# Bias rows of the second pair by TensorE, and the last quarter of the first feed-forward weights loaded later

### What is the reference?

```python
h = gelu(cond @ W0 + b0); h = gelu(h @ W1 + b1)
att = softmax(h @ W2 + b2)                              # (32, 8)
agg_w = einsum('bk,koi->boi', att, weight)              # one 64x64 matrix per batch row
agg_b = att @ bias_k                                    # one bias of 64 per batch row
y = einsum('boi,bih->boh', agg_w, x) + agg_b[:, :, None]
Q, K, V = y * q_bind, y * k_bind, y * v_bind            # 4 heads of 256
attn = where(causal, sigmoid(4 * scale * Q @ K^T), 0)
x = x + attn @ V
c = conv1d(x, w, groups=4, taps=9) + (cond @ c_weight^T + fside)[:, :, None]
gate = softmax of the 16 largest of (c @ Wq^T) @ keys^T, scattered to 64 experts
z = (c @ A^T) * gate                                    # 64 experts x rank 8
out = x + 2 * z @ B^T
```

### What was edited?

For the second pair the spread bias rows are made by two products on TensorE, behind the first `agg`, into the free last quarter of `ps_t`, and copied to `bias_bc[1]` by ScalarE; their DMA goes, and the counts of the waits on `bias_in` are adapted. The last quarter of `a_raw` is issued by ScalarE behind the second pair's `m_out`, ahead of the first two `b_raw` loads, in place of right behind quarters 1 and 2. Its rounding (`a_high(3)`) moves behind `x_high((1, 0))`.

```diff
@@ sync
             sp.wait_ge(bias_out, 16)
-            bias_first(1, 0)
             bias_first(0, 1)
@@ scalar
-            for i in range(1, PIECES):
+            for i in range(1, PIECES - 1):
                 a_load(i)
...
+            def bias_second_rows():
+
+                act.wait_ge(bias1_mm, 1)
+                nc.scalar.activation(bias_bc[1][:, :, 0, :], ps_t[:, 3 * P:4 * P].rearrange("p (b s) -> p b s", b=2),
+                                     ACT.Copy).then_inc(bias1_rdy, 1)
...
                 if a is not None:
                     m_out(a)
                 if is_first(a):
+                    bias_second_rows()
                     agg_out(0, 1)
...
                 if is_first(c):
+                    a_load(PIECES - 1)
                     b_load(0)
                     b_load(1)
                     a_high(2)
-                    a_high(3)
                     act.wait_ge(c_rdy, 2)
                     nc.scalar.activation(c_hi[:, 0:Q // 2], c_sb[:, 0:Q // 2], ACT.Copy).then_inc(c0hi_rdy, 1)
                     x_high((1, 0))
+                    a_high(3)
@@ vector, y_out
                 if is_first(pair):
                     dve.wait_ge(bias0_rdy, 1)
+                elif is_second(pair):
+                    dve.wait_ge(bias1_rdy, 1)
                 else:
-                    wait(dve, bias_in[par], pair[0] * 16 + 16 * par)
+                    wait(dve, bias_in[par], pair[0] * 16)
@@ vector, bias_mask
                 if j == 0 and not is_first(pair):
-                    wait(dve, bias_in[par], pair[0] * 16 + 16 * par)
+                    if is_second(pair):
+                        dve.wait_ge(bias1_rdy, 1)
+                    else:
+                        wait(dve, bias_in[par], pair[0] * 16)
@@ tensor
+            def bias_second():
+
+                pe.wait_ge(bias_sb_rdy, 1)
+                for b in range(2):
+                    last = nc.tensor.matmul(ps_t[:, 3 * P + b * S:3 * P + (b + 1) * S],
+                                            att_t[:, 2 + b:3 + b].to_broadcast([NK, P]),
+                                            pk[0:NK, ck["bias_k"]], start=True, stop=True)
+                last.then_inc(bias1_mm, 1)
...
                 if is_first(pair):
                     pe.wait_ge(bias_sb_rdy, 1)
+                    pe.wait_ge(bias1_rdy, 1)
...
                 if is_first(a):
                     agg(0, 0)
+                    bias_second()
                 if c is not None:
                     conv(c, 0, G)
```

More of the change, by code:

```diff
@@ L207, in adaln_attn_ffn_kernel @@
         bias0_rdy = sem("bias0_rdy")
+        bias1_mm = sem("bias1_mm")
+        bias1_rdy = sem("bias1_rdy")
         bias_mm = sem("bias_mm")
```

### Where does the old version spend its time?

One profiled execution on the slowest core, in us unless ns is written; L12 is line 12 of the kernel. 1 busy time (PEld: TensorE's weight loads), 2 busy tenths in 40 slices (PEclk: granted clock), 3 DMA queues, 4 the chain that ended last, 5 costly groups with the idle time before them and its releaser, 6 DMA issues.

```text
span 350.6 us, 8072 instructions
## 1 busy us (share of the span) xinstructions
PE 345.3 (98%) x2819; PEld 321.4 (92%) x2819; DVE 228.9 (65%) x633; ACT 85.5 (24%) x172; POOL 112.8 (32%) x87
## 2 busy tenths in 40 slices
PE   7999999999999999999999999999999999999996
PEld 6889989999898999989899998989999898999995
DVE  5788997748565674856567485656847566583643
ACT  5317350402113040221304022130402213030210
POOL 4347135231242423125241322424132242411110
PEclk9999999999999999999999999999999999999999
DMA  6968635235252423414242341424325142502202
GB/s 227 365 175 249 134 139 127 78 85 114 72 83 90 96 76 95 100 67 79 93 97 76 87 108 67 76 80 106 83 87 110 54 89 70 111 6 78 44 30 92
DMA packets 41319, 35.87 MB, mean 102 GB/s; under 512 B 16400, under 2 KB 33368, under 8 KB 41304
## 3 DMA queue, kind: packets, MB, share of 16 engines
q1 hardware_dynamic: 38084, 29.62, 33.2%
q10 hardware_dynamic: 3220, 6.05, 5.2%
HBM read 17.65 MB, written 9.46 MB: 77 GB/s over the span
## 4 chain that ended last, share of the span: by engine, by line
PE 96%; DMA 1%; ACT 1%; POOL 1%; DVE 0%; issue 0%; SPq 0%; ACTq 0%; DVEq 0%; POOLq 0%
PE ps_c L1309 17%; PE ps_z L1391 8%; PE ps_z L1400 8%; PE ps_z L1392 8%; PE ps_y L1246 7%; PE ps_z L1447 7%; PE ps_z L1448 7%; PE ps_z L1452 7%; PE ps_y L1292 6%; PE ps_s L1264 5%; PE ps_s L1275 2%; PE ps_t L1408 2%; PE ps_z L1337 1%; DMA bias_bc<-bias_d 1%; PE ps_t L1325 1%; PE ps_y L1400 1%
## 5 line engine op out<-in xcount | busy, mean ns | idle before, releaser
L561 POOL TENSOR_TENSOR c_lo<-c_sb,c_hi 128x1024 fp32r<-128x1024 f32 x15 | 36.0, 2398 | 125.9 <-ACT c_hi L752 119.9
L1309 PE MATMUL ps_c<-toep_sb,xg 128*128 128x128 f32 x512 | 64.2, 278 | 0.0
L1309 PEld LDWEIGHTS ps_c<-toep_sb,xg 128*128 128x128 f32 x512 | 59.9, 191 | 1.1
L1391 PE MATMUL ps_z<-a_hi,c_hi 128*128 128x264 f32 x224 | 60.1, 300 | 0.0
L520 POOL TENSOR_TENSOR kT<-yT,qk 128x512 f32<-128x512 f32 (+1 forms) x32 | 32.2, 1026 | 79.2 <-DVE yT L905 79.2
L1392 PE MATMUL ps_z<-a_lo,c_hi 128*128 128x264 f32 x224 | 56.8, 283 | 0.0
L1095 DVE TENSOR_TENSOR o_sb<-ps_z,x_sb 128x512 f32<-128x512 f32 x30 | 20.6, 691 | 49.0 <-PE ps_z L1452 49.0
L1447 PE MATMUL ps_z<-b_hi,zt_hi 128*128 128x512 f32 x112 | 43.7, 390 | 0.0
L1448 PE MATMUL ps_z<-b_lo,zt_hi 128*128 128x512 f32 x112 | 43.7, 390 | 0.0
L1392 PEld LDWEIGHTS ps_z<-a_lo,c_hi 128*128 128x128 f32 x224 | 42.3, 189 | 0.0
L1391 PEld LDWEIGHTS ps_z<-a_hi,c_hi 128*128 128x128 f32 x224 | 42.2, 188 | 0.0
(11 more groups left out here) (204 smaller groups left out, 575.6 us busy)
## 6 DMA issues: line engine op xcount, KB each, us to landing
out<-o_sb SPq DMA_DIRECT2D x31, 256.0 KB, 2.0
x_sb<-in_x SPq DMA_DIRECT2D x15, 512.0 KB, 3.4
xg<-x_sb SPq DMA_DIRECT2D x118, 64.5 KB, 2.5
a_raw<-in_a_t ACTq DMA_DIRECT2D x4, 528.0 KB, 5.5
b_raw<-in_b_t ACTq DMA_DIRECT2D x4, 512.0 KB, 5.6
bias_bc<-bias_d SPq DMA_DIRECT2D x31, 64.0 KB, 3.2
xg<-x_sb ACTq DMA_DIRECT2D x10, 64.5 KB, 3.0
wk<-in_pair_w SPq DMA_DIRECT2D x2, 256.0 KB, 4.2
```

Of the source, the lines that this page charges most:

```text
L561: nc.gpsimd.tensor_tensor(c_lo[:], c_sb[:], c_hi[:].bitcast(F32), ALU.subtract).then_inc(clo_rdy, 1)
L1309: last = nc.tensor.matmul(ps_c[j][:, g * P:(g + 1) * P], xg[:, j, g, k:k + M], toep_sb[:, g, k, :], start=(k == 0), stop=(k == 1))
L1391: nc.tensor.matmul(bank, c_hi[:, q, :], a_hi[:, q, cols], start=(q == 0), stop=False)
```

### How long did it take before?

| | |
|---|---|
| median of 3 runs | 353.18 us (352.36 to 353.43) |
| profiled execution | 352.58 us, span 350.6 us |
| TensorE matmul busy | 345.3 us, 98% |
| VectorE busy | 228.9 us, 65% |
| ScalarE busy | 85.5 us, 24% |
| GpSimd busy | 112.8 us, 32% |
| granted TensorE clock | 1.0 |
| DMA, mean over the span | 102 GB/s |
| DMA, 8.8 to 17.5 us | 365 GB/s |

### What happened to the run time?

The kernel needs nearly the same time, 0.40% more.

The changed kernel took 353.95 us (median of 20 runs, 352.56 to 357.43), the kernel before 352.86 us (20 runs, 352.0 to 354.21). The ratio is 1.0040, with a 95% interval of 1.0024 to 1.0057: slower by 0.4%, or 1.4 us. The profiled execution took 354.21 us, its span is 352.4 us against 350.6, and the granted clock is 1.0 in both. The changed kernel also varies more: its two longest runs, 356.64 and 357.43 us, have a granted clock of 0.995. (One later run of the kernel before, 357.93 us with the same low clock, was in a slow state and counts in no ratio.)

The account below looks back on a forecast made before the run. The prediction took TensorE, 98% busy, to bound the kernel, with only the opening up to the first z product counting. It summed 353.18 - 0.3 (opening gain) + 0.1 (stall) = 353.0 us, range 352.1 to 354.1.

Parts of the forecast that it names:

- the moved load lands at about 33.4 to 34 us: Opening, last a_raw quarter: issued at about 29 us, needed at 33.9 or 33.6, so a stall of 0 to 0.4 us.
- the sum: Whole kernel: 353.18 us, less 0.3 gained in the opening, plus 0.1 for the stall, gives 353.0 us.
- the best of the b_raw loads: Basis for the moved load's landing: b_raw loads issued at about 29 us took 4.4 us at best.
- The case named as the way to the other side: First z product: the moved load takes 6 us, lands at 35 and stalls TensorE for 1.4 us, giving 354.4 us.
- from the third pair on nothing of the change is left: Loop from the third pair on: only how early TensorE gets through the opening, to 32.12 us, counts.
- a shift at 32 us is carried unchanged to the end: From the first z product, at 32.12 us, to the end: a shift there stays the same size.
- yT starts 0.4 us earlier: Second pair, opening: without the bias DMA yT can come up to 0.79 us earlier; about 0.4 us survives.
- 0.1 to 0.3 us is gained up to the z product: Opening: scores end some 0.3 us earlier, but the tanh is held by xg issues, so 0.1 to 0.3 us gained.
- the score products lost their two waits: Opening: scores start slightly later but lose two waits on kT, 1.08 us for 32 in place of 1.60.
- the tanh started behind the xg issues: ScalarE, opening: the tanh, at 26.61 us, can't start before its xg issues are through, 26.09 plus 0.4.
- The two added products: TensorE, between agg and the m product: two small fp32 products with K of 8, estimated at 0.4 us.

### Why was the prediction wrong?

Forecast was 353.0 us, no measurable difference; measured is a ratio of 1.0040 (353.95 us against 352.86), slower by 1.4 us. The main cause is the last quarter of a_raw, which lands after TensorE wants it. With the late load alone the kernel took 354.54 us against 352.76, ratio 1.0042 (1.0017 to 1.0068). In the traces, the stage from the start of the first z product to the next score product takes 0.8 to 1.6 us longer when the load is late. Nearly as large is a wait of 0.7 us that the added TensorE instructions cause 300 us later, in the last pair; the stretch from 300 us to the end is 0.9 to 1.0 us longer for it. Against both stands a gain of about 0.5 us that the timed runs leave for the bias rows themselves.

- **Forecast: the moved load lands at about 33.4 to 34 us and stalls TensorE for 0 to 0.4 us.** This is the step that failed first. The mechanism was the right one, the size was off: the sum put 0.1 us on the stall; the quarter was issued at 28.36 us and took 6.64 us, TensorE waited 1.33 us in the first z product, and this stage grew from 7.07 to 8.68 us. The forecast leaned on the best of the b_raw loads of the kernel before (4.4 us to landing); their median was 5.6 us, and with that the stall would have been put at about 1 us. In four traces with the late load at this place it took 5.4 to 6.6 us, the waits were 0.5, 0.7, 1.0 and 1.33 us, and the stage was 0.8, 1.0, 1.2 and 1.6 us longer than its 7.07 us. Three comparisons with and without the late load put its mean price at 0.42% (load alone against before), 0.28% (1.0040 against 1.0012 with only the bias rows), and 0.23% (1.0017 against 0.9994, both with fewer TensorE instructions, the second with an unread transfer in the load's place): 0.8 to 1.5 us. The case named as the way to the other side, 6 us to landing and 1.4 us of stall, is close to what the profiled execution did.
- **Wait, not contention.** With the quarter loaded early and an equal transfer, read by nobody, in the late place, the kernel took 353.04 us against 353.27 of before (0.9994, 0.9977 to 1.0012), and the stage of the z product took the 7.06 us that it takes without such a transfer. The Trainium skill, page "DMA: Bandwidth & Descriptors", section "Issuing engines are not separate DMA queues", says that transfers of all issuers run on the same 16 DMA engines and interleave. The trace agrees: from 28.4 to 35 us in the changed kernel two queues share the 16 engines, one with 62.9% of their time and one with 28.0%. How much this sharing lengthens the quarter's landing is not shown: with the two b_raw loads moved behind the quarter it landed after 5.60 us, and in the three kernels with them beside it after 5.44, 5.88 and 6.64.
- **Forecast: from the third pair on nothing of the change is left, and a shift at 32 us is carried unchanged to the end.** This was wrong as well. At 52 us the changed kernel was 1.08 us behind, at 300 us 0.90, at the end 1.8. What is added behind 300 us is a wait of 0.7 us on an xg transfer (a 64.5 KB part of x) of the last pair, which landed after 4.2 us instead of 3.1. A packet of the DMA queue named "instruction", of 0.02 MB and 0.94 us if it is on one DMA engine, came while xg was under way (4.1 to 4.6 us behind the first xg issue instead of 5.5 to 6.0). The kernel before, with nothing changed but two warm-up products split in four and two waits that are long met, showed the same packet, the same 4.2 us and the same wait. The kernel with the bias rows alone and 8 TensorE instructions fewer lost the wait and went from 1.0012 to 0.9984; the changed kernel with the same edit went from 1.0040 to 1.0017. That makes 0.8 to 1.0 us for the packet, and the traces say 0.9 to 1.0: from the y pass near 300 us to the end they take 52.5 to 52.6 us with the wait and 51.5 to 51.7 without. Ten traces are in line: in five the packet came 4.0 to 4.7 us behind the first xg issue and TensorE waited, in five it came 5.0 to 6.4 us behind and TensorE didn't.
- The Trainium skill, page "Runtime: NRT & Kernel Launch", section "Instruction fetch mechanics", states that each engine's instruction memory is refilled in blocks of 16 KiB by a DMA queue that its sequencer drives, and calls the cost of a block boundary mostly hidden. The size agrees with the 0.02 MB of the packets here. The cost to the engine that fetches may be hidden, but the one to the transfer beside it wasn't: 0.7 us of wait.
- **Forecast: yT starts 0.4 us earlier, and 0.1 to 0.3 us is gained up to the z product.** Right in kind, and for the z product not shown. In the profiled pair yT, the sum of the second pair's y product and its bias, started 0.77 us earlier and the z product 0.34 us earlier, the score products lost their two waits, and the tanh started behind the xg issues, as forecast. Counted from the y product that feeds it, yT started 1.97 to 2.02 us later in the three traces with the bias by DMA and 1.23 to 1.26 us later in the seven with the bias by TensorE, so this gain is firm. The z product's start isn't: it lies from 31.78 to 33.00 us in the seven, and at 32.12, 32.92 and 32.99 in the three. The two added products took 0.58 us where 0.4 was estimated. With the packet's wait out of the way, by wider warm-up products, the kernel with the bias rows alone measured 0.9984 (0.9968 to 0.9999), 0.6 us of gain. The wider warm-ups have a part in it that wasn't measured by itself, but the first y product starts with them at 9.28 to 9.44 us, as without. In the change that gain was outweighed.
- **The sum** was -0.3 + 0.1; measured it is about -0.6 (bias rows) + 0.9 (packet) + 1.1 (late load) = +1.4 us. The terms come from separate comparisons, with intervals about 0.3% wide or wider, so their fit is not exact knowledge of each. The last two are borne out by the lengths of their stages in the traces; the first is borne out by timed runs alone.
- **Open** is why the changed kernel with the quarter issued 2.2 us earlier, ahead of ScalarE's tanh, took 354.92 us (1.0052): no wait on a_raw was left, the tanh came 1.0 us later because ScalarE was issuing, but the timed runs are slower than the profiled one and their reason wasn't seen. That the early packet takes its time from just the DMA engine that the late xg rows are on is the likely link, but it isn't shown. Nor is it shown what makes the longest runs. Of all the runs, seven have a granted clock of 0.995 or less, from 355.76 to 357.93 us; five are of the three kernels in which TensorE waits for the late quarter with the b_raw loads beside it, one is of the kernel before, and one, of the kernel with the bias rows alone and wider warm-ups, was profiled: 2.4 us of waiting, then 3.6 us at about half the clock.

### What carries over to other kernels?

A load moved just ahead of its first use is priced by its slowest landings in that company, not by the best transfer nearby: here about 1 us of missing slack cost about 1 us and widened the spread of the runs from about 2 to 5 us. Price it by the length of the stage it is in, from one fixed instruction to another: that came out alike to 0.01 us in six traces, while whole runs scatter by 2 us. Where a kernel is full to 98% and differences are a few tenths of a per cent, a handful of instructions more on one engine can shift when a packet of instructions is transferred; look for a new wait far from the change, and try the old kernel with dummy instructions before the change is credited or blamed.

### What did the runs show of the hardware?

- An instruction packet (0.02 MB, 11.5 to 15.8% of 16 engines in a window of 0.5 us, so 0.9 to 1.3 us if it is on one of them) beside xg transfers of 64.5 KB goes with a slowest landing of 4.2 to 4.3 us instead of 3.0 to 3.1. Eight TensorE instructions more, with two waits, or eight fewer decided it.
- The same 528 KB load took 5.4, 5.6, 5.9 and 6.6 us at nearly the same place in four kernels.
- Halving a product's columns didn't halve its time: eight TensorE products of 64 columns took 1.81 us and eight of 128 columns 2.08 us, each beside eight weight loads (1.83 and 1.78 us). With two of the four warm-up products split in this way the first y product started at 10.06 us instead of 9.37. Written as two of 256 columns it started at 9.28 to 9.44 us in three traces; with four of 128 columns at 9.21 to 9.42 in six.
- Behind 2.4 us in which TensorE waited, the granted clock fell from 1.0 to about 0.5, the lower of its two levels, for 3.6 us; behind the waits of 0.5 to 1.33 us for the late quarter it stayed at 1.0.
